# Projections, softmax bounds and modulation rows of an adaLN block become filler of its first attention tile, and the ternary weights move later

## The chip, the cores and the metric

The kernel runs on all 8 cores of one Trainium2 chip, one batch element to a core. The cores don't exchange anything. The metric is the device time of the slowest core, in microseconds (us), and lower is better. TensorE is called PE, VectorE DVE, ScalarE ACT, GpSimd POOL and the queue of SyncE SP. Each engine takes its own instructions in order, and they wait for one another through semaphores.

## The reference

One layer on x of 2048 tokens by 1024 channels per core:

```python
mod = (silu(c) @ wmod).reshape(B, 6, 1, -1)
sa, ca, ga, sb, cb, gb = (mod[:, i] for i in range(6))
ga, gb = [(2 * (g >= 0) - 1) * maximum(abs(g), 0.25) for g in (ga, gb)]
h = layernorm(x) * (1 + ca) + sa
x = x + ga * attn(h, Wq, Wk, Wv, Wo)      # below
h = layernorm(x) * (1 + cb) + sb
x = x + gb * ffn(h)                       # below

# attn: 16 pairs of heads, head size 32, values 64 wide
q, k = rope(x @ Wq) * 32 ** -0.5, rope(x @ Wk)
probs = softmax(q @ k.T)
w = probs[:, :, 0] - lam * probs[:, :, 1]
a = w @ v;  a = a * rsqrt(mean(a * a) + 1e-5) * subln_g * (1 - lambda_init)
return a @ Wo

# ffn: weights (1024 by 4096, three of them) and activations quantised
weight_quant(w) = clip(round(w / s), -1, 1) * s, with s = mean(abs(w))
act_quant(x)    = clip(round(x * t), -128, 127) / t, with t = 127 / max(abs(x)) per token
return bitlinear(silu(bitlinear(x, w_gate)) * bitlinear(x, w_up), w_down)
```

A ternary weight needs the mean of the whole matrix first, so each of the three 16 MB matrices is read twice: once to be summed, once to be made ternary.

## The kernel before, in words

**Preparation.** Four token blocks of 512 are layernormed into h (bf16, channels on partitions), with the squares and the affine step on ACT and the rest on DVE and POOL. PE makes 32 value tiles (L696) between them, and 12 blocks of the modulation vector: 4 as columns (`mod`, b < 4, shift and scale of the first norm), 8 as rows broadcast to all partitions (b of 4 to 11). Then come 64 projection tiles of 8 matmuls (L735): 32 for queries, 32 for keys. DVE rotates each out of PSUM with three operations (L1120 to L1122), POOL adds the halves into `qo` (L580), ACT squares it (L950), PE sums the squares (L707), and SP stores the tile to HBM. Beside it the gate and up weights are read in 32 pieces of 1 MB into the place of x, and ACT sums them (L956). From the largest norms comes one bound for each head (`mneg`), which the softmax subtracts.

**Attention.** There are 512 steps, 8 to a pair of heads, 16 pairs to a query tile of 512 tokens, 4 tiles. A step is: four score matmuls into `pb0` and `pb1`, two exponentials of 128x1024 on ACT (L966, L968), 16 value matmuls (L791). After 8 steps DVE normalises the pair (L1174 to L1181), and POOL takes the difference of the two softmaxes and its square (L589, L591). After two pairs POOL takes an inverse root (L601) and PE turns the tile ("AT").

**Filler.** `_schedule` lays the other work into the steps, by a list of lines in order of rank, a cost for each piece and a room of 2.45 in a step. "O" is the output projection of 128 tokens, "G", "U" and "D" are gate, up and down, "XT" and "PT" are turns, "WS" is the sum of weights across partitions. A piece of 4 matmuls of 512 columns costs 1.0. The first filler matmuls stand at step 134, and the line ends at step 631. In steps below 514 the filler has two PSUM banks, `pv1` and `pm`, and a piece's bank is free again when its reader has read it (`take`, `fread`).

**Weight pieces.** `wpiece` and `wstep` put 68 pieces of 1 MB at steps 4 + 2n: 32 ternary ones of gate and up straight into SBUF (`wgr`, `wur`), 4 of the output weights, 16 sums of down, 16 ternary ones of down that go to HBM (`wdq`). POOL issues the load of piece n + 2 one step after DVE has used piece n (`load_w`, two buffers `wfp`), and DVE works on them in its own order (`weight_piece`, L1071, L1075, L1084). The gates (`gates`, about ten DVE operations on 128x1024) stand at step 9.

## Time and profile before

| | us |
|---|---|
| runs | 2328.95, 2244.72, 2252.96 |
| median | 2252.96 |
| profiled execution, time | 2251.85 |
| its span (slowest core) | 2250.8 |
| spans of the 8 cores | 2223.3 to 2250.8 |
| first exponential starts | 419.26 |
| PE, DVE, ACT, POOL busy | 1787.7, 1200.9, 1329.0, 386.9 |
| HBM read, written | 271.00 MB, 25.23 MB |

The span runs from the first to the last instruction of a core, and the time of the execution is a little more. Busy times are sums over the span: an engine can be idle on average and still set the pace of one stage. The rows on which the prediction rests follow after the change.

### The profile page before, as it was taken

The page shows a single profiled execution, that of the slowest core. Times are in us where ns is not written, and L with a number is a line of the kernel's source. Part 1 is how long each engine was busy: PE and PEld are TensorE (multiplying, and loading weights), DVE is VectorE, ACT ScalarE, POOL GpSimd, SP SyncE. Part 2 cuts the span into 40 slices and gives each one's busy share as a digit, 9 for nine tenths or more (in the row PEclk, how much of TensorE's full clock was granted, in tenths as well). Part 3 has the DMA queues.
Part 4 walks back from the last instruction along what each step waited for, and adds up shares of the span by engine and source line. Part 5 has one row for each costly group of instructions (what it writes and reads, how often), then busy time and mean ns, then how long its engine had stood idle before and what let it go on. Part 6 is the DMA issues. An engine that isn't in the chain of part 4 may idle for free.

```text
span 2250.8 us, 43160 instructions; the slowest of 8 cores (2223.3 to 2250.8 us)
## 1 busy us (share of the span) xinstructions
PE 1787.7 (79%) x15432; PEld 906.5 (40%) x15432; DVE 1200.9 (53%) x1914; ACT 1329.0 (59%) x1398; POOL 386.9 (17%) x452
## 2 busy tenths in 40 slices
PE   2458588567677668898989888898998889878997
PEld 0123133233344334444444444444444444434443
DVE  4352388477655675555433555544255554436673
ACT  2333356667677656677778766777877677631110
POOL 2132356122222321001101110110110011010000
PEclk8688799555555579899986999998699999869999
DMA  9969988456677761032241043233103223402324
GB/s 199 184 71 144 220 261 261 141 173 216 200 222 234 254 188 57 25 119 71 83 118 37 25 126 88 76 103 118 37 25 118 86 71 117 118 1 71 99 85 140
DMA packets 114934, 280.15 MB, mean 124 GB/s; under 512 B 12840, under 2 KB 49960, under 8 KB 106280
## 3 DMA queue, kind: packets, MB, share of 16 engines
q1 hardware_dynamic: 78840, 149.46, 23.7%
q0 software_dynamic: 35888, 127.93, 21.2%
q8 instruction: 130, 2.13, 0.4%
q14 instruction: 76, 0.62, 0.1%
HBM read 271.00 MB, written 25.23 MB: 132 GB/s over the span
## 4 chain that ended last, share of the span: by engine, by line
PE 45%; DMA 18%; DVE 17%; issue 11%; POOL 4%; ACT 3%; DVEq 1%; SPq 1%; POOLq 0%; ACTq 0%
PE pv L805 7%; PE pm L805 7%; PE pvz L791 7%; DMA wfp<-wd 5%; PE pm L819 5%; PE pb L771 4%; DMA qd<-qo 3%; PE pb L805 3%; DMA wmb<-wmod 2%; DMA kd<-qo 2%; DMA wfp<-wu 2%; ACT eB L968 2%; POOL yr L601 2%; DMA wds<-wdq 2%; PE pv L819 1%
## 5 line engine op out<-in xcount | busy, mean ns | idle before, releaser
L966 ACT ACTIVATE eA<-pb,mneg 128x1024 bf16<-128x1024 f32 x512 | 571.6, 1116 | 398.2 <-PE pb L772 389.6
L968 ACT ACTIVATE eB<-pb,mneg 128x1024 bf16<-128x1024 f32 x512 | 567.9, 1109 | 34.2 <-PE pb L778 34.0
L791 PE MATMUL pvz<-vv,eA 128*128 128x65 bf16 x4096 | 252.8, 214 | 103.9 <-DVE nrm L1181 103.4
L791 PEld LDWEIGHTS pvz<-vv,eA 128*128 128x128 bf16 x4096 | 208.4, 110 | 263.8 <-issue 210.7
L771 PE MATMUL pb<-qq,kk 32*128 32x512 bf16 x512 | 238.4, 466 | 44.7 <-ACT eA L966 12.7
L777 PE MATMUL pb<-qq,kk 32*128 32x512 bf16 x512 | 238.8, 466 | 33.6 <-ACT eB L968 33.2
L791 PE MATMUL pvz<-vv,eB 128*128 128x65 bf16 x4096 | 254.5, 214 | 0.0
L778 PE MATMUL pb<-qq,kk 32*128 32x512 bf16 x512 | 242.4, 473 | 0.0
L772 PE MATMUL pb<-qq,kk 32*128 32x512 bf16 x512 | 242.2, 473 | 0.0
L589 POOL TENSOR_TENSOR dif<-nrm 128x256 f32<-128x256 f32 x64 | 54.4, 849 | 950.5 <-DVE nrm L1181 950.5
L791 PEld LDWEIGHTS pvz<-vv,eB 128*128 128x128 bf16 x4096 | 202.3, 112 | 0.0
L819 PE MATMUL pm<-wds,pT 128*128 128x512 fp8e4 x608 | 157.9, 395 | 6.1 <-DMA wds<-wdq 4.3
L805 PE MATMUL pv<-wur,xq 128*128 128x512 fp8e4 x488 | 121.9, 392 | 7.1 <-DVE pr L1274 6.9
L805 PE MATMUL pm<-wgr,xq 128*128 128x512 fp8e4 x448 | 111.0, 389 | 2.4 <-DVE pr L1274 1.7
L580 POOL TENSOR_TENSOR qo<-t1r,t2r 128x512 bf16<-128x512 f32 x64 | 81.2, 1270 | 95.3 <-DVE t2r L1122 36.4
L950 ACT ACTIVATE sqb<-qo 128x512 bf16<-128x512 bf16 x64 | 40.1, 627 | 96.2 <-POOL qo L580 95.9
L1075 DVE TENSOR_SCALAR wgt<-wfp,hcol 128x2048 bf16<-128x2048 f32 x48 | 63.4, 1320 | 61.0 <-DMA wfp<-wd 26.3
L1285 DVE TENSOR_REDUCE rmx<-pr 128x1 f32<-128x512 f32 x128 | 87.8, 686 | 15.1 <-DVE pr L1281 3.7
L979 ACT ACTIVATE pr<-pb,gsc 128x512 f32<-128x512 f32 x16 | 11.0, 689 | 139.2 <-PE pb L805 139.2
L805 PE MATMUL pv<-wgr,xq 128*128 128x512 fp8e4 x384 | 92.9, 386 | 0.0
L1120 DVE TENSOR_TENSOR t1r<-pb,s_costab 128x512 f32<-128x512 f32 x64 | 44.3, 692 | 87.3 <-PE pb L735 58.3
L1315 DVE TENSOR_SCALAR pT<-pv 128x512 bf16<-128x512 f32 x80 | 55.3, 691 | 66.1 <-PE pv L862 66.1
(232 smaller groups left out, 2799.1 us busy)
## 6 DMA issues: line engine op xcount, KB each, us to landing
wds<-wdq SPq DMA_DIRECT2D x128, 512.0 KB, 4.1
wfp<-wd POOLq DMA_DIRECT2D x32, 1024.0 KB, 7.7
vv<-vd SPq DMA_DIRECT2D x64, 260.0 KB, 3.8
xt<-wg POOLq DMA_DIRECT2D x16, 1024.0 KB, 9.7
xt<-wu POOLq DMA_DIRECT2D x16, 1024.0 KB, 8.4
kk<-kd SPq DMA_DIRECT2D x128, 128.0 KB, 2.8
wfp<-wg POOLq DMA_DIRECT2D x16, 1024.0 KB, 5.9
wfp<-wu POOLq DMA_DIRECT2D x16, 1024.0 KB, 6.6
```

The lines of the kernel that those rows point to most:

```text
L580: g.tensor_tensor(qo[m % 4][:], t1r[m % 2][:], t2r[m % 2][:], ALU.add).then_inc(sm("qo_set"), 1)
L771: t.matmul(pb0[:, 0:512], k[0:32, ks], q[0:32, :], start=True, stop=True, tile_position=(0, 0))
L772: t.matmul(pb0[:, 512:1024], k[64:96, ks], q[64:96, :], start=True, stop=True, tile_position=(64, 0)).then_inc(sm("sc_a"), 1)
L777: t.matmul(pb1[:, 0:512], k[32:64, ks], q[32:64, :], start=True, stop=True, tile_position=(32, 0))
L778: t.matmul(pb1[:, 512:1024], k[96:128, ks], q[96:128, :], start=True, stop=True, tile_position=(96, 0)).then_inc(sm("sc_b"), 1)
L791: ins = t.matmul(pvz[:, o:o + VW], e[:, 512 * h + 128 * c:512 * h + 128 * (c + 1)], va, start=(j == 0 and h == 0 and c == 0), stop=(j == 7 ...
L805: ins = t.matmul(b, xq[:, 128 * kc:128 * (kc + 1)], w[:, INNER * kc + 512 * ib:INNER * kc + 512 * (ib + 1)], start=(kc == 0), stop=(kc == 7))
L819: ins = t.matmul(b, pT[c % 2][:, 128 * ic:128 * (ic + 1)], wds[q % NWD][:, 512 * (ic % 8):512 * (ic % 8 + 1)], start=(ic == 0), stop=(ic = ...
L966: s_.activation(eA[s % 2][:], pb0[:], AF.Exp, scale=float(SCAL), bias=mneg[:, 2 * p:2 * p + 1]).then_inc(sm("exp_a"), 1)
L968: s_.activation(eB[s % 2][:], pb1[:], AF.Exp, scale=float(SCAL), bias=mneg[:, 2 * p + 1:2 * p + 2]).then_inc(sm("exp_b"), 1)
L1075: v.tensor_scalar(wgt[:], x[:], hcol[:, w:w + 1], None, ALU.is_gt).then_inc(sm("w_gt"), 1)
L1285: v.reduce_max(rmx[t % 2][:, ib:ib + 1], p[:], axis=AX.X, apply_absolute_value=True).then_inc(sm("p_max"), 1)
```

## The change

- Ahead of attention stay the four blocks of h, 4 of 12 blocks of the modulation vector, the value tiles of half of the heads (16, `wv` in two halves) and the 8 projection tiles of the first two pairs ("duo" 0), with their bounds.
- 56 projection tiles ("P"), 16 value tiles ("V"), 8 modulation rows ("R"), and for each further duo two norm matmul groups ("NM") and one spread ("NB") become filler of steps 0 to 95. `PACE` holds the line of projections to 1.9 units a step. Projections go duo by duo, keys first.
- POOL makes the squares of the projections (`sqb`), which ACT made. A group of four squares is reused after the norm matmuls of the group before it. Bounds are made per duo (`norm_max`, `bound_max`, `bound`), and ACT waits for a duo's bound at every 16th step of the first tile.
- The rows are loaded one by one into one buffer (`wmb0`), each after the matmuls of the one before.
- There are 100 weight pieces instead of 68. The 32 sums of gate and up come first, on DVE, then 32 ternary pieces of gate and up, which now go to HBM (`wgq`, `wuq`) since h still holds their place, and are loaded back in 16 loads of 0.5 MB (`load_res`) from step 95 on. Then the 4 output pieces (steps 136 to 142), the 16 sums (147 to 171) and the 16 ternary pieces of down (172 to 196). The gates stand at step 116.
- "O" starts at step 143 (134 before), "G" at 158 (144), "D" at 206 (180). The line still ends at step 631. SBUF is laid out anew in five regions for this.

```diff
+COST = {... "P": 1.0, "V": 1.0, "R": 1.0, "NM": 0.9, "NB": 0.1}
+NSUM, NWO, NWC = 32, 4, 100
+PACE = 1.9
+FFN_AT = 158
+DOWN_AT = 206
+def wstep(n):
+    return 2 + (21 * n) // 10 if n < 68 else 147 + (8 * (n - 68)) // 5
...
-    lines = (turns, sums, outs, lead, stream)
+    lines = (turns, sums, norms, outs, lead, proj, stream)
+    held = lambda line: line is proj and s >= 9 and credit <= 0
...
+        def load_row(b):
+            g.wait_ge(sm("mod_mm"), b)
+            g.dma_start(wmb0[:].rearrange("p (k c) -> p k c", k=8), ...).then_inc(sm("row_in"), 16)
+        def rotate(m):
             g.wait_ge(sm("rope_step"), 3 * m + 3)
...
             g.tensor_tensor(qo[m % 4][:], t1r[m % 2][:], t2r[m % 2][:], ALU.add).then_inc(sm("qo_set"), 1)
+            g.wait_ge(sm("qo_set"), m + 1)
+            if m >= 4:
+                g.wait_ge(sm("norm_mm"), m // 4)
+            g.tensor_tensor(sqb[m % 4][:], qo[m % 4][:], qo[m % 4][:], ALU.mult).then_inc(sm("sq_set"), 1)
...
+            for m in range(8, 64):
+                if s == done[("P", m)]:
+                    rotate(m)
+            for b in range(4, 12):
+                if s == (40 if b == 4 else done[("R", b - 1)] + 1):
+                    load_row(b)
-                if wpiece(n)[0] == "tern" and n >= 52 and s == wstep(n) + 1:
+                if wpiece(n)[0] == "tern" and s == wstep(n) + 1:
                     store_w(n)
```

The queue of PE, from the value matmuls of step 1 on (`vv` values, `eA` and `eB` exponentials, `qq` and `kk` queries and keys), before:

```order
L791 MATMUL pvz<-vv,eA 128x65 x8
L791 MATMUL pvz<-vv,eB 128x65 x8
L771 MATMUL pb<-qq,kk 128x512
L772 MATMUL pb<-qq,kk 128x512
L777 MATMUL pb<-qq,kk 128x512
L778 MATMUL pb<-qq,kk 128x512
```

and now, around step 43 (`wkb`, `wvb` key and value weights, `mdiag` the norms to be spread):

```order
L841 MATMUL pm<-mdiag,c_one 128x32
L810 MATMUL pv<-wvb,h 128x512 x8
L912 MATMUL pvz<-vv,eA 128x65 x8
L912 MATMUL pvz<-vv,eB 128x65 x8
L892 MATMUL pb<-qq,kk 128x512
L893 MATMUL pb<-qq,kk 128x512
L898 MATMUL pb<-qq,kk 128x512
L899 MATMUL pb<-qq,kk 128x512
L828 MATMUL pm<-h,wkb 128x512 x8
```

Eight matmuls of 512 columns stand in each step where there were none.

The queue of POOL in the first tile, between two differences of head pairs, before:

```order
L589 TENSOR_TENSOR dif<-nrm 128x256 [waits pv_read,attb_set]
L591 TENSOR_TENSOR sqd<-dif 128x256 [waits dif_set]
L595 TENSOR_SCALAR mt<-ssq 128x8 [waits ssq_set]
L601 TENSOR_TENSOR yr<-mt,rtexp 128x8 [waits mt_set]
L611 DMA wfp<-wu 128x2048 [waits w_used] x4
```

and now, near steps 70 to 72 (`wmb` a modulation row, `wgq` ternary gate weights in HBM, `wfp` a weight piece):

```order
L732 DMA wgq<-wqn 128x2048 [waits w_used]
L726 DMA wfp<-wg 128x2048 [waits w_used]
L679 TENSOR_TENSOR qo<-t1r,t2r 128x512 [waits rope_step,qk_stored2,sq_set]
L683 TENSOR_TENSOR sqb<-qo 128x512 [waits qo_set,norm_mm]
L691 TENSOR_TENSOR mp<-mm_1,hexp 128x4 [waits mm_set,mneg_set]
L693 TENSOR_SCALAR mneg<-mp 128x4 [waits mp_set]
L649 DMA wmb<-wmod 128x8x512 [waits mod_mm]
L704 TENSOR_TENSOR dif<-nrm 128x256 [waits pv_read,attb_set]
L706 TENSOR_TENSOR sqd<-dif 128x256 [waits dif_set]
```

The loads of weights and rows and the difference now stand behind squares that wait for PE's norm matmuls.

DVE's queue near step 8 of the first tile now (`t1r`, `t2r` the rotation, `wsp` a weight sum, `nrm` a normalised pair), where before only weight pieces stood between two normalisations:

```order
L1198 TENSOR_REDUCE wsp<-wfp 128x1 [waits w_in0]
L1244 TENSOR_TENSOR t1r<-pm,s_costab 128x512 [waits p_mm,qo_set]
L1245 TENSOR_TENSOR t2r<-pm,s_sintab 64x512
L1246 TENSOR_TENSOR t2r<-pm,s_sintab 64x512
L1318 RECIPROCAL rz<-pvz 128x8 [waits pv_mm]
L1320 TENSOR_SCALAR rz<-rz,nlam 128x4 [waits attn_step]
L1325 TENSOR_TENSOR nrm<-pvz,rz 128x256 [waits attn_step]
```

A rotation waits for POOL (`qo_set`), and a normalisation stands behind both.

## Rows read from the trace of the kernel before

**Rows 1.** The page, its first line.

```profile
span 2250.8 us, 43160 instructions; the slowest of 8 cores (2223.3 to 2250.8 us)
```

**Rows 2.** The page, granted PE clock in tenths, 40 slices of 56 us.

```profile
PEclk8688799555555579899986999998699999869999
```

**Rows 3.** Busy by stage: length, PE, weight loads, DVE, ACT, POOL, clock, DMA share, GB/s.

```profile
0.00:412.00 412.00, 246.64 (x1094) 94.88 (x1094) 213.09 (x311) 169.32 (x245) 149.78 (x146) 0.85 0.88 189
456.00:788.00 332.00, 232.59 (x2270) 129.06 (x2268) 215.85 (x192) 234.00 (x224) 88.33 (x107) 0.50 0.70 220
850.00:1160.00 310.00, 274.96 (x2808) 146.49 (x2808) 160.55 (x311) 222.76 (x225) 29.00 (x38) 0.95 0.28 81
1160.00:1198.00 38.00, 33.27 (x324) 18.45 (x324) 4.74 (x13) 33.59 (x33) 4.52 (x6) 0.50 0.18 50
1994.00:2251.00 257.00, 218.78 (x1076) 101.12 (x1076) 156.81 (x276) 22.12 (x33) 6.31 (x12) 0.92 0.26 86
```

**Rows 4.** First exponential of each step (L966) by stretch: length, busy (count), clock, DMA.

```profile
848.20:1029.40 181.20, 60.28 (x54) 0.91 0.21 65
850.20:1160.00 309.80, 107.17 (x96) 0.95 0.28 81
1160.00:1198.40 38.40, 17.89 (x16) 0.50 0.18 49
```

**Rows 5.** Waits from 456 to 788 us: total, times, longest.

```profile
PE pvz L791 <- DVE nrm L1181: 51.0, 14, 13.7
...
DVE wgt L1075 <- DMA wfp<-wu: 18.5, 13, 2.9
```

**Rows 6.** Weight pieces on DVE: ns min/median/max, first and last start.

```profile
L1084 DVE SCALAR_TENSOR_TENSOR wur<-wfp,nhcol,wgt x16: 2350/2352/2624, 531.5 to 620.5; 128x2048 fp8e4<-128x2048 f32 x16
...
L1071 DVE TENSOR_REDUCE wsp<-wfp x16: 2279/2286/2286, 645.3 to 724.4; 128x1 f32<-128x2048 f32 x16
...
L1084 DVE SCALAR_TENSOR_TENSOR wqn<-wfp,nhcol,wgt x16: 2350/2352/3036, 731.0 to 840.9; 128x2048 fp8e4<-128x2048 f32 x16
...
L1066 DVE TENSOR_TENSOR wob<-wfp,garow x4: 2291/2292/2705, 623.7 to 639.3; 128x2048 bf16<-128x2048 f32 x4
```

**Rows 7.** Timeline, POOL's last query tile, ACT's first exponential: start, length.

```profile
399.45 1.26 POOL L580 TENSOR_TENSOR qo<-t1r,t2r 128x512 bf16<-128x512 f32 x1 [0.88 <-DVE t2r L1122]
...
419.26 1.12 ACT L966 ACTIVATE eA<-pb,mneg 128x1024 bf16<-128x1024 f32 x1
```

**Rows 8.** Timeline, ACT, second and third block of the layernorm.

```profile
74.87 5.77 ACT L908 ACTIVATE h<-xt,modc,capl 128x512 bf16<-128x512 f32 x8 [10.30 <-DVE xt L1042]
...
110.16 4.27 ACT L894 ACTIVATE xs<-xt 128x512 bf16<-128x512 f32 x8
...
128.71 5.76 ACT L908 ACTIVATE h<-xt,modc,capl 128x512 bf16<-128x512 f32 x8 [10.29 <-DVE xt L1042]
```

**Rows 9.** DMA queues: one modulation row (165 to 182 us), then 456 to 788 us.

```profile
q0 software_dynamic: 1040, 1.05, 50.2%
...
wmb<-wmod POOLq DMA_DIRECT2D x2, 1024.0 KB, 11.6
...
q0 software_dynamic: 12417, 60.83, 55.1%
```

**Rows 10.** Groups up to 412 us: one of DVE's three rotation operations.

```profile
L1120 DVE TENSOR_TENSOR t1r<-pb,s_costab 128x512 f32<-128x512 f32 x64 | 44.3, 692 | 87.3 <-PE pb L735 58.3 <-POOL qo L580 27.9
```

**Rows 11.** Timeline, PE, value tiles after a pause and in a run.

```profile
135.09 3.57 PE L696 MATMUL pvz<-wA,h 128*128 128x512 bf16 x8 [14.74 <-ACT v L919]
...
189.22 1.89 PE L696 MATMUL pv<-wA,h 128*128 128x512 bf16 x8
```

**Rows 12.** POOL's square, ternary pieces beside it, then sums: ns min/median/max, first and last.

```profile
L591 POOL TENSOR_TENSOR sqd<-dif x7: 612/1411/2477, 474.2 to 610.2; 128x256 f32<-128x256 f32 x7
...
L591 POOL TENSOR_TENSOR sqd<-dif x4: 612/612/612, 652.7 to 718.2; 128x256 f32<-128x256 f32 x4
```

**Rows 13.** Loads of modulation blocks, all twelve.

```profile
DMA to landing us min/median/max: 10.0/17.5/49.9
```

More of the change, by code:

```diff
@@ L192, in _schedule @@
         used += COST[key[0]]
-        done[key[:3]] = s
+        credit -= COST[key[0]]
+        if key[0] not in PARTS or key[-1] == PARTS[key[0]] - 1:
+            done[name(key)] = s
     return fill
@@ L211, in _emit @@
         for k in fill.get(s, []):
-            key = k[:3] if k[0] in PARTS else k
+            key = name(k)
             if key not in done:
@@ L339, in _emit @@
+    x2 = x2a + [at(s5, "x2_4", [128, D], F32)]
+    wds = [at(s5, f"wds{i}", [128, 4096], FP8) for i in range(NWD)]
+    s5.close()
+    pT, wmb = [pT0, pT1], [wmb0, wmb1]
     base.close()
@@ L361, in _emit @@
     bank_of, before = {}, {}
-    last, shut, nth = {}, {}, 0
+    ahead = {("P", m): bankQ[m % 4] for m in range(8)}
+    ahead.update({("NM", 0): pm[:, :], ("NM", 1): pv0, ("NB", 0): pv1[:, :]})
+    last, shut, nth = {0: ("NB", 0), 1: ("NM", 0)}, {}, 0
     for s in range(last_step + 1):
         for k in fill.get(s, []):
-            key = k[:3] if k[0] in PARTS else k
+            key = name(k)
             nth += 1
@@ L372, in _emit @@
                 last[b], shut[b] = key, None
-            if k[0] not in PARTS or k[3] == PARTS[k[0]] - 1:
+            if k[0] not in PARTS or k[-1] == PARTS[k[0]] - 1:
                 shut[bank_of[key]] = nth
     def fb(key):
-        return ring8[bank_of[key]]
+        return ahead[key] if key in ahead else ring8[bank_of[key]]
     def fread(key):
@@ L466, in load_qkv @@
                 y.wait_ge(sm("pv_mm"), 8 * (n - 1))
+            if n == 0:
+                y.wait_ge(sm("h_set"), 32)
+            if n < NPAIR and n % 2 == 0:
+                for i in range(4):
+                    y.wait_ge(sm(f"qk_stored{i}"), 32 * (n // 2 + 1))
+            if n in (0, 8):
+                for i in range(2):
+                    y.wait_ge(sm(f"v_stored{i}"), 32 * (n // 8 + 1))
             p, q, i = n % NPAIR, n // NPAIR, n % 2
@@ L642, in pool_program @@
                 inverse_root(s // 16 - 1)
+            for m in range(8, 64):
+                if s == done[("P", m)]:
+                    rotate(m)
+            for d in range(1, NDUO):
+                if s == done[("NB", d)] + 1:
+                    bound(d)
+            for b in range(4, 12):
+                if s == (40 if b == 4 else done[("R", b - 1)] + 1):
+                    load_row(b)
             for t in range(NT):
@@ L871, in pe_program @@
             if s + 1 < NSTEP:
-                if sum(COST[k[0]] for k in todo) < 1.5:
+                if sum(COST[k[0]] for k in todo) < 1.5 and (s + 1) % 8:
                     scores(s + 1, True, todo)
@@ L936, in act_program @@
         affine(1)
-        v_out(0, 8)
+        for u in range(8):
+            v_out(u)
         squares(2)
@@ L940, in act_program @@
         affine(2)
-        v_out(8, 16)
+        for u in range(8, 12):
+            v_out(u)
         squares(3)
@@ L1087, in weight_sums @@
         def weight_sums(k):
[L1088 to L1089 removed]
+            v.wait_ge(sm("w_used"), 84 if k else 32)
             ws = (0, 1) if k == 0 else (2,)
@@ L1309, in turned_p @@
             v.wait_ge(sm("pt_mm"), NIB * t + ib + 1)
-            if t == 0 and ib == 0:
-                for i in range(2):
-                    v.wait_ge(sm(f"wq_stored{i}"), 16 * 8)
+            if t == 1 and ib == 0:
+                v.wait_ge(sm("w_used"), NWC)
             if t >= 2 and ib == 0:
@@ L1347, in evacuate @@
                 attend(key[1])
+            elif kind == "P" and key[2] == 1:
+                rope(key[1])
+            elif kind == "NM":
+                norm_max(key[1])
+            elif kind == "NB":
+                bound_max(key[1])
         for s in range(end_step + 1):
```

627 lines of the change are left out of this document (352 added, 275 removed).

## The prediction

> **What bounds the kernel now.** I read the spans and the granted clock first [rows 1, 2]. The cores agree within 1.2%, so one core's path can be followed. The profiled execution took 2251.85 us, 1.1 us more than its span and 1.1 us less than the median of 2252.96 us. My sum is made against 2251.85.
>
> The busy time by stage [rows 3] shows four stages. In the first 412 us the DMA engines are 88% busy and TensorE (PE) is 60% busy. This is preparation: layernorm, value, query and key projections, modulation, and 32 MB of weights read only to be summed. Then come 512 attention steps, 128 to each token tile. The first tile, up to 788 us, has no filler. Its PE is granted half the clock (0.50), and 16 steps take about 46 us. The other three tiles carry the output and feed-forward matmuls as filler, at a clock of 0.95, and a tail of 257 us follows.
>
> What a step costs is read from [rows 4]. ScalarE (ACT) runs two exponentials of 1.12 us in each. Without filler a step takes 38.4/16 = 2.40 us. The 96 steps up to 1160 us carry 185 units of filler (one unit is 4 matmuls of 512 columns) and take 309.8/96 = 3.23 us. So a unit costs (3.23 - 2.40)/1.93 = 0.43 us inside a step, while in preparation 8 matmuls, two units, take 1.73 us from start to start [rows 11]. That is the room the change wants.
>
> In the first tile neither ACT nor PE sets the pace. The value matmuls, and the exponentials behind them, wait for VectorE (DVE), which in turn stands in its own queue behind a weight piece that hasn't landed [rows 5]. Pieces come every 89/15 = 5.93 us when ternarised into SBUF, 79.1/15 = 5.27 us when summed, 109.9/15 = 7.33 us when ternarised and stored to HBM, and 15.6/3 = 5.2 us for the output weights [rows 6]. Sixty-eight pieces, two steps apart, make that tile 369 us.
>
> **The change, part by part.**
>
> Start of attention, 419.3 us before [rows 7]. What stays ahead: four layernorm blocks, 16 value tiles (of 32, with one of two halves of the weights) and 8 of 64 projections. The second block of h ends at 80.6 us [rows 8]. The value weights' half is now queued ahead of two modulation loads, which costs about 6 us (one such load keeps the DMA engines busy for 50.2% of 17 us, 8.5 us [rows 9]). So 87 us. Six more value tiles are 12 us, since the modulation matmuls that stood between them are gone: 99. From the squares of a block to its h takes 134.5 - 110.2 = 24.3 us [rows 8], four value tiles then 8.5 us (one at half clock [rows 11]): 123, 132, 156, 164.6. Projection, then rotation on DVE (3 x 0.69 us [rows 10]), then GpSimd (POOL) with the sum of 1.27 us and a square of about 1.25 us (twice the 0.612 of a square of 256 columns [rows 12]): 168.4 plus 8 x 2.6 gives the last query tile at 188. Before, the last one started at 399.5 and the first exponential at 419.3, through store, load and table load [rows 7]. That is 20 us, and 2 more because a value load and two weight pieces are issued into it: **210 us**, 209 earlier. Bounds 197 and 230.
>
> Steps 0 to 56: 57 steps at 2.40 + 0.43 x 2.0 = 3.26 us give 186. DVE needs per step 0.6 rotations of 2.07, a sum of 2.29 every 2.1 steps and 0.3 for attention, 2.65 of 3.26 us. POOL, at 2.5 us per projection tile, 0.4 us of attention and 0.3 us of issuing, needs 2.2. Both fit, but in order. POOL's first square of each group of four waits for the norm matmuls of the group before, and behind it stand the next weight load and the difference of a finished pair, for which DVE and then PE wait. The trace has no such wait. Below it is 0, above one whole step (3.3 us) at each of 8 norm groups, 26 us. I take 17 us, nearer the top, since DVE's queue is 80% full: **203**.
>
> Steps 57 to 91: 65 units, so 35 x 2.40 + 28 = 112 us if nothing else counts. But seven modulation rows are loaded one after the other into one buffer, each issued once the matmuls of the last are done. Alone they land in 11.6 us and in the crowded preparation in 17.5 [rows 9, 13], and mostly three steps, 10 us, are left for that. With 16 + 3 us a round, seven rounds take about 133 us, and the steps outside them 23. The DMA engines say the same: seven rows at 8.5, 17 pieces at 3.0 (55.1% of 332 us for 60.8 MB [rows 9]), 11 stores at 1, and about 29 for query, key and value traffic, 150 us of work. **155**, bounds 119 and 195.
>
> Steps 92 to 142 have no filler and would take 122 us. They hold 21 ternary pieces 2.1 steps apart that are now stored and loaded back, four output pieces, and the gates (about 9 us of DVE, moved here from step 9). A ternary piece lies between 5.93 and 7.33 [rows 6]. Gate and up weights land sooner than down weights, but a reload of 0.5 MB per two pieces comes in. I take 6.9: 145 + 19 + 9 = **173**, bounds 150 and 190.
>
> Steps 143 to 196: 16 sums at 1.6 steps, now beside full filler, 16 x 5.3 + 14 = 99. Then 16 ternary down pieces with store, 7.33 each as before: 117. Together **216**, against 181 now [rows 4], bounds 195 and 235.
>
> So step 197 starts at 210 + 203 + 155 + 173 + 216 = 957 us, against 1029.4 [rows 4]: 72 earlier. The feed-forward filler starts later (step 158, not 144) and leaves 555 units for steps 197 to 511 against 519: 36 x 0.43 = 15.5 us given back. The tail holds 232 units in both, so its 257 us [rows 3] stay. The whole: 2251.85 - 72 + 15 = **2195 us**.
>
> One cost I put at nothing: the squares go from ACT, where they took 0.63 us, to POOL. In the ternary stretch before, the square of 256 columns took 1.41 us in the median and up to 2.48, but in the stretch of sums 0.612 flat [rows 12]. The 16 tiles projected beside ternary pieces have 32 POOL operations; at 0.8 us more each, 26 us, and POOL's total of about 90 us still lies inside the 100 us of those steps, so it stays covered. If every operation paid 1.87 us more, POOL would need 125 us and the sum would be 2218. The Trainium skill (SBUF — State Buffer, "Who interferes with whom") speaks against this move: a VectorE operation with two SBUF inputs, or in a two-port mode, and a GpSimd operation that reads SBUF exclude each other for a whole instruction, while a reduction never does. By that rule, too, the trace agrees on the sums (0.612 flat), and the sum by its full blocking would be 2218, by the median row 2195.
>
> **The rivals.**
>
> *It overlaps as planned.* The rows hide behind PE, POOL's order costs nothing, and ternary pieces go at 6.2. Then 200 + 186 + 119 + 158 + 197 = 860 to step 197, and 2098 us. For it: DVE and POOL have room on paper. Against it: each stretch of weight pieces in the trace is slower than its DVE work (3.7 us a piece).
>
> *The gain is spent again.* Rows land in 17.5 us and POOL takes a step to issue them: seven rounds at 24 us and the rest make 195 for steps 57 to 91. With ternary pieces at 7.3 (+8) and 3.7 us in steps 0 to 56 (+8) the whole is 2251, no change. For it: the 17.5 was seen while DMA was 90% busy, as it will be there. Against it: that median includes loads queued behind 4 MB of others.
>
> *Slower: PE stays at half clock in the filled first tile.* Each wait for DVE, POOL or a row lets PE stand, and after a pause the trace shows 8 matmuls at 3.57 instead of 1.89 us [rows 11]. At half clock a step without filler keeps PE busy for 33.3/16 = 2.08 us [rows 3], and 8 filler matmuls add 3.4: 5.5 us a step. Steps 0 to 56 would take 314 (+111), 57 to 91 183 (+28): 2334 us. For it: the unfilled first tile runs at 0.50 with PE 70% busy. Against it: filled steps run at 0.95, and a step bound by PE leaves it no pause, so it should recover. The gain is lost once some 40% of these steps run so, and slower than 2298 needs three quarters.
>
> **How the numbers follow.** A measurement of this kernel can tell 2% from no change, 2208 and 2298 us. My forecast, with its own range of 2150 to 2240, gets 0.54, of which 0.36 lies under 2208. The full overlap gets 0.17, the spent gain 0.20 (0.17 within 2%, 0.03 above), and the half clock 0.09 (0.08 above). Faster 0.53, same 0.36, slower 0.11. The bounds of the terms, not all at once, give 2130 below. Above, most of the spent gain is taken in, to 2270, and the half clock is left out.
>
> **What would show it.** First exponential near 210 us. Steps 0 to 56 at a clock over 0.9 and 3.3 to 3.7 us each. PE or PE's queue waiting for modulation-row loads some 5 us at a time, seven times, with DMA above 85% busy there. Steps 92 to 142 at a clock near 0.5, with gaps of about 7 us between ternary pieces. Step 197 near 957 us, and a difference of about +15 us from there to the end. Wrong would be: a start after 230, filled steps of 4.5 us or more, or rows that never make PE wait. The sum hangs most on the stretch 57 to 91 and on the pace of stored ternary pieces.

## The result: slower by 3%, and the profile after

The changed kernel took 2319.69 us (median of 4 runs, 2311.99 to 2326.72) against 2252.96 us for the kernel before beside it. The ratio is 1.0305, 95% interval 1.0242 to 1.0369. I had predicted 2195 us and a range up to 2270, so the sign was wrong as well. The profiled execution took 2326.72 us on its slowest core. In some executions the cores of one die run at a lower granted clock and the time is some per cent longer; every time and ratio given here is of the other executions.

The first two rows of the page after, span and granted clock, answer to [rows 1, 2]:

```profile
span 2325.7 us, 43373 instructions; the slowest of 8 cores (2294.5 to 2325.7 us)
...
PEclk9668988876855578786999999999599999869888
```

Next the busy time by stage, cut at the starts of steps 0, 57, 92, 143 and 197 of that core, in the columns of [rows 3]:

```profile
0.00:204.30 204.30, 77.79 (x400) 31.29 (x400) 91.98 (x128) 57.91 (x94) 65.05 (x62) 0.77 0.58 118
204.30:429.70 225.40, 168.31 (x1566) 84.81 (x1566) 151.32 (x183) 129.31 (x130) 105.53 (x113) 0.88 0.64 179
429.70:638.30 208.60, 117.28 (x980) 57.65 (x981) 123.32 (x145) 78.53 (x78) 97.66 (x98) 0.75 0.61 160
638.30:824.20 185.90, 103.78 (x1042) 57.77 (x1040) 116.58 (x109) 106.46 (x104) 57.00 (x73) 0.51 0.77 251
824.20:1067.20 243.00, 160.06 (x1468) 83.50 (x1468) 175.12 (x222) 124.63 (x126) 61.14 (x76) 0.79 0.55 176
1067.20:2049.00 981.80, 871.45 (x8906) 465.85 (x8905) 480.14 (x921) 711.26 (x709) 101.65 (x134) 0.92 0.30 89
```

The preparation ends at 204 us as planned. In the next four stretches no engine is busy for more than 75% of the time, and the DMA engines for no more than 77%: in the third row TensorE (PE) is busy for 117 of 209 us, VectorE (DVE) for 123, GpSimd (POOL) for 98, and the DMA engines 61%. Each of them waits for another, in a fixed order.

The waits in steps 57 to 91 (total, times, longest):

```profile
POOL qo L679 <- DVE t2r L1246: 77.1, 12, 16.1
...
DVE t1r L1244 <- PE pv L828: 25.9, 5, 15.4
PE pv L802 <- DMA wmb<-wmod: 25.8, 3, 12.7
PE pm L802 <- DMA wmb<-wmod: 24.0, 2, 14.0
```

POOL waits for DVE's rotation, DVE for PE's projection, and PE for a modulation row's load. The 49.8 us of the last two rows are the head of that chain.

The table gives all runs by stretch, in us. Each number is the median over the eight cores of one profiled execution, of the distance between the starts of the first exponentials of the steps named (the slowest core alone differs from it by a few us, but by 24 us in the tail of the changed kernel). The last column is the median time of the slowest core over all executions, so it is not the sum of its row. Differences in the text are taken before rounding.

| kernel | to step 0 | 0-56 | 57-91 | 92-142 | 143-196 | 197-511 | tail | time |
|---|---|---|---|---|---|---|---|---|
| before | 415 | 165 | 96 | 163 | 182 | 962 | 258 | 2253.0 |
| my forecast | 210 | 203 | 155 | 173 | 216 | 978 | 257 | 2195 |
| changed | 201 | 228 | 210 | 186 | 243 | 981 | 254 | 2319.7 |
| e1 rows once | 201 | 232 | 169 | 186 | 245 | 981 | 256 | 2272.5 |
| e2 rows in prep | 213 | 223 | 172 | 176 | 242 | 979 | 254 | 2278.8 |
| e3 eight squares | 201 | 223 | 206 | 185 | 245 | 978 | 254 | 2307.2 |
| e4 rows spread | 200 | 229 | 179 | 186 | 244 | 980 | 256 | 2286.6 |
| e5 light vector | 200 | 219 | 200 | 163 | 201 | 978 | 254 | 2229.0 |
| e6 light pieces | 199 | 201 | 195 | 131 | 183 | 978 | 255 | 2153.9 |
| e7 late stores | 200 | 229 | 211 | 188 | 244 | 980 | 253 | 2318.6 |
| e8 rows, squares, stores | 208 | 223 | 169 | 181 | 245 | 980 | 253 | 2271.6 |
| e9 sums first | 209 | 256 | 187 | 195 | 203 | 979 | 254 | 2300.6 |
| e10 sums first, faster | 209 | 288 | 185 | 190 | 192 | 979 | 255 | 2310.5 |
| e11 sums first, slow fill | 208 | 256 | 177 | 203 | 203 | 977 | 256 | 2289.5 |
| e12 sums first, early load | 207 | 236 | 164 | 212 | 203 | 978 | 254 | 2269.8 |
| e13 early load | 207 | 216 | 162 | 177 | 250 | 981 | 255 | 2261.4 |
| e14 early load, slow fill | 208 | 238 | 156 | 218 | 203 | 978 | 254 | 2262.9 |
| e15 repaced | 207 | 217 | 193 | 169 | 244 | 981 | 254 | 2278.7 |
| e16 repaced, slow fill | 208 | 218 | 176 | 178 | 242 | 981 | 257 | 2272.1 |
| e17 before, early load | 416 | 166 | 96 | 161 | 183 | 961 | 258 | 2247.9 |
| e18 changed, early load | 201 | 222 | 204 | 184 | 243 | 980 | 254 | 2299.2 |

The change saved 214 us ahead of step 0 and spent 63, 114, 23, 61 and 19 us in the five stretches behind it.

### The profile page after: what moved, and what is told of

Its sections match the earlier page's. It is cut to its first block, busy times and chain, and to the rows that moved or that the text cites. A ratio compares the mean times of both kernels' runs of the same rounds, so it can differ in the third digit from the quotient of the medians.

```text
span 2325.7 us, 43373 instructions; the slowest of 8 cores (2294.5 to 2325.7 us)
## 1 busy us (share of the span) xinstructions
PE 1740.4 (75%) x15446; PEld 888.3 (38%) x15446; DVE 1296.0 (56%) x1981; ACT 1231.2 (53%) x1269; POOL 494.3 (21%) x566
## 3 DMA queue, kind: packets, MB, share of 16 engines
HBM read 279.46 MB, written 33.62 MB: 135 GB/s over the span
## 4 chain that ended last, share of the span: by engine, by line
PE 49%; DVE 16%; DMA 14%; issue 13%; POOL 4%; ACT 3%; SPq 1%; DVEq 1%; POOLq 0%; ACTq 0%
PE pv L926 7%; PE pvz L912 7%; PE pm L926 7%; PE pm L940 5%; PE pb L892 5%; DMA wmb<-wmod 3%; DMA wfp<-wu 3%; PE pb L926 3%; DMA wfp<-wg 2%; ACT eB L1092 2%; POOL yr L716 2%; PE pb L940 1%; DMA wds<-wdq 1%; PE pvz L926 1%; DVE wgt L1202 1%
## 5 line engine op out<-in xcount | busy, mean ns | idle before, releaser
L912 PE MATMUL pvz<-vv,eA 128*128 128x65 bf16 x4096 | 239.2, 207 | 104.5 <-DVE nrm L1325 102.7
L892 PE MATMUL pb<-qq,kk 32*128 32x512 bf16 x512 | 221.2, 432 | 83.6 <-DMA vv<-vd 31.3
L912 PE MATMUL pvz<-vv,eB 128*128 128x65 bf16 x4096 | 239.0, 207 | 0.0
L898 PE MATMUL pb<-qq,kk 32*128 32x512 bf16 x512 | 224.2, 438 | 17.5 <-ACT eB L1092 17.5
L704 POOL TENSOR_TENSOR dif<-nrm 128x256 f32<-128x256 f32 x64 | 52.5, 820 | 848.6 <-DVE nrm L1325 848.5
L899 PE MATMUL pb<-qq,kk 32*128 32x512 bf16 x512 | 225.9, 441 | 0.0
L893 PE MATMUL pb<-qq,kk 32*128 32x512 bf16 x512 | 225.1, 440 | 0.0
L912 PEld LDWEIGHTS pvz<-vv,eB 128*128 128x128 bf16 x4096 | 187.9, 107 | 0.0
L940 PE MATMUL pm<-wds,pT 128*128 128x512 fp8e4 x672 | 174.6, 396 | 6.2 <-DMA wds<-wdq 3.9
L1198 DVE TENSOR_REDUCE wsp<-wfp 128x1 f32<-128x2048 f32 x48 | 109.5, 2282 | 37.6 <-DMA wfp<-wu 14.4
L1207 DVE SCALAR_TENSOR_TENSOR wqn<-wfp,nhcol,wgt 128x2048 fp8e4<-128x2048 f32 x48 | 118.0, 2458 | 8.3 <-DVE wgt L1202 8.0
L926 PE MATMUL pv<-wgr,xq 128*128 128x512 fp8e4 x424 | 107.7, 396 | 16.1 <-DVE pr L1418 16.1
L926 PE MATMUL pm<-wur,xq 128*128 128x512 fp8e4 x376 | 96.8, 400 | 0.7 <-DVE pr L1418 0.5
L1429 DVE TENSOR_REDUCE small<-pr 128x1 f32<-128x512 f32 x128 | 87.8, 686 | 14.4 <-DVE pr L1425 2.8
```

Source lines behind the costliest of these rows:

```text
L892: t.matmul(pb0[:, 0:512], k[0:32, ks], q[0:32, :], start=True, stop=True, tile_position=(0, 0))
L893: t.matmul(pb0[:, 512:1024], k[64:96, ks], q[64:96, :], start=True, stop=True, tile_position=(64, 0)).then_inc(sm("sc_a"), 1)
L898: t.matmul(pb1[:, 0:512], k[32:64, ks], q[32:64, :], start=True, stop=True, tile_position=(32, 0))
L899: t.matmul(pb1[:, 512:1024], k[96:128, ks], q[96:128, :], start=True, stop=True, tile_position=(96, 0)).then_inc(sm("sc_b"), 1)
L912: ins = t.matmul(pvz[:, o:o + VW], e[:, 512 * h + 128 * c:512 * h + 128 * (c + 1)], va, start=(j == 0 and h == 0 and c == 0), stop=(j == 7 ...
L926: ins = t.matmul(b, xq[:, 128 * kc:128 * (kc + 1)], w[:, INNER * kc + 512 * ib:INNER * kc + 512 * (ib + 1)], start=(kc == 0), stop=(kc == 7))
```

## The experiments

### The modulation rows: e1, e2, e4

e1 loads row 4 alone and multiplies it eight times. The seven other loads are left out, and those rows hold wrong values.

```
 def load_row(b):
+    if b > 4:
+        return
     g.wait_ge(sm("mod_mm"), b)
...
-    t.wait_ge(sm("row_in"), 16 * (b - 3))
+    t.wait_ge(sm("row_in"), 16)
```

> The change with the modulation rows' weights loaded once: row 4's megabyte is loaded, and all eight rows of the first tile multiply it, so that seven loads of 1 MB (rows 5 to 11) are left out and those rows hold wrong values. Theory 1 (the first tile is late because rows 4 to 11 come one after another through one buffer, TensorE stands before them in its fixed order, and each load shares the DMA with the weight pieces): the about 50 us that TensorE waits for rows between steps 57 and 91 go, and some of the excess beside them; step 92 comes 50 to 70 us earlier than in the changed kernel (638), and the time is 2250 to 2275. Theory 2 (the squares and norms of the filler on GpSimd and VectorE set the pace of those steps): step 92 moves by 15 us at most, and the time stays at 2300 to 2320. Theory 3 (the sixteen-plus-sixteen ternary gate and up pieces, stored and fetched again, set it): as theory 2.

2272.5 us (2269.8 to 2302.3 in three executions), ratio to before 1.0141 (1.0056 to 1.0226). Steps 57 to 91 fell from 210 to 169 us and no other stretch moved by more than 4 us, so theory 1 stands, but with 41 us, short of the 50 to 70. Even with no row to wait for, a step there costs 169/35 = 4.8 us, where my forecast had 3.2 for such steps. PE's largest waits are then for VectorE, and VectorE waits for PE's projections:

```profile
PE pvz L914 <- DVE nrm L1327: 15.7, 4, 6.1
DVE t1r L1246 <- PE pv L830: 11.1, 5, 5.1
DVE t1r L1246 <- PE pm L830: 11.0, 5, 3.5
```

e2 brings rows 4 to 9 back into the preparation, where they alternate between two buffers, and starts row 10's load at step 2. Cuts of the edit:

```
+MOD_AT = {9: 4, 11: 5, 13: 6, 15: 7}
...
+            for b in ((), (4, 5), (6, 7), (8, 9))[ts]:
+                load_mod(b)
...
+                if u in MOD_AT:
+                    mod_prep(MOD_AT[u])
```

> One part of the change undone: rows 4 to 9 are computed in the preparation again, between value projections and queries, as before the change; rows 10 and 11, and all key, query and value filler stay in the first tile. Theory 1 (serial row loads): the preparation takes back 15 to 35 us (six rows of 8 matmuls each and 6 MB of loads), the first tile gives 50 to 60 us: 2270 to 2295. Theory 2 (GpSimd's squares and VectorE's norms) and theory 3 (gate and up pieces): the preparation's loss alone counts, 2335 to 2350.

2278.84 us, 1.0129 (1.0107 to 1.0152): 12 us lost before step 0, 5 won in steps 0 to 56, 38 in steps 57 to 91, 10 in steps 92 to 142. Theory 1 again. Six of the eight rows cost 12 us in the preparation and were worth 53 us outside of it.

e4 leaves all eight rows in the tile, spread out, and starts row 4's load at step 0 (40 in the changed kernel), so each load has over ten steps to land.

```
-            for i, b in enumerate(range(lo, hi)):
-                tiles.insert(3 * i + 2, ("R", b))
+        if d == 6:
+            tiles.insert(4, ("R", 9))
+        tiles.append(("R", d + 3 if d < 6 else d + 4))
```

> The change with rows 4 to 11 spread over the first tile, one behind each pair of heads from the second on (two behind the seventh), and row 4's load started at step 0 in place of step 40. Nothing is left out. Theory 1: each row then has over ten steps, 40 us and more, to land behind the one before, against 10 to 14 us that TensorE waited for each in the changed kernel; nearly all of the 50 us goes, but the transfers stay and still share the DMA: 2265 to 2290, with steps 0 to 56 up to 10 us slower and steps 57 to 91 50 us faster. Theory 2 and theory 3: the work in the tile is the same, 2310 to 2325.

2286.6 us, 1.0156 (1.0132 to 1.0180): 31 us off steps 57 to 91, and about 1 us added in each of two others. The same transfers, spread, cost little. It is the serial chain, not the 7 MB.

The parts of one round can be read from the changed kernel's timeline (start, length, engine and work, idle before), PE's and POOL's rows in order of time:

```profile
461.88 3.57 PE L802 MATMUL pm<-wmb,silb 128*128 128x512 bf16 x8 [13.95 <-DMA wmb<-wmod]
...
472.55 1.04 POOL L683 TENSOR_TENSOR sqb<-qo 128x512 bf16<-128x512 bf16 x1 [0.20 <-POOL qo L679]
473.53 0.96 POOL L649 DMA_DIRECT2D wmb<-wmod  x1
...
483.74 1.87 PE L802 MATMUL pm<-wmb,silb 128*128 128x512 bf16 x4 [10.00 <-DMA wmb<-wmod]
```

The row's matmuls end at 465.4. POOL issues the next load only at 473.5, behind the rotation and the square of the step that follows, which wait for PE and VectorE; the row can be multiplied at 483.7. Over the seven rounds the issue comes 10.2 us after the last matmul in the mean, the next row's first matmul 12.2 us after the issue, and its own matmuls take 3.9 us: 26.3 us a round.

### GpSimd's order: e3, e7

```
-sqb = [... for i in range(4)]
+sqb = [... for i in range(8)]
...
-            if m >= 4:
-                g.wait_ge(sm("norm_mm"), m // 4)
+            if m >= 8:
+                g.wait_ge(sm("norm_mm"), m // 4 - 1)
```

> The change with eight buffers of squares in place of four, so that GpSimd's squares of a key or query piece no longer wait for the norm matmuls of the piece before, but of the one before that. Nothing is left out. Theory 2 (GpSimd and its ring of squares hold up the filler): each of the 14 projections of the first tile gets some 1 to 2 us back, and the time is 2290 to 2305. Theory 1 (row loads) and theory 3 (pieces): no more than 5 us, 2315 to 2322.

2307.2 us, 1.0274 (1.0227 to 1.0321) against 1.0305 for the changed kernel: 7 to 12 us faster, with intervals that overlap, and 8 us by stretches (4 in each of the first two). That lies between the two forecasts. The squares are a small part, and theory 2 falls as the main cause.

e7 stores each ternary piece one step later.

```
-                if wpiece(n)[0] == "tern" and s == wstep(n) + 1:
+                if wpiece(n)[0] == "tern" and s == wstep(n) + 2:
```

> The change with the store of each ternary piece issued one step later in GpSimd's program (in the changed kernel GpSimd waited at such stores 47 to 92 us in a stretch, with the squares and the next piece's load queued behind). Nothing is left out. Theory D (GpSimd's waits at its stores hold up the squares of keys and queries and the loads): 8 to 20 us faster, 2300 to 2312. Theories A to C: GpSimd's waits are only idle time, the next load goes out after the same piece anyway: 2314 to 2325.

2318.6 us, 1.0317 (1.0290 to 1.0344), no change. POOL's long waits at its stores (55.4 us for the down weight between steps 143 and 197) moved to the loads behind them (55.1 us). They were idle time that nobody missed. Theory D fell in this form.

### What the weight pieces cost: e5, e6

Both leave out work, and their results are wrong. e5 lets VectorE read 64 of 2048 columns of 94 pieces; e6 also loads only those. All stores, and the second loads of gate and up, stay. Parts of e5's edit:

```
-                v.reduce_sum(wsp[:, c:c + 1], x[:], ...
+                v.reduce_sum(wsp[:, c:c + 1], x[:, 0:64], ...
...
+            k = 2048 if c < 2 else 64
-            v.tensor_scalar(wgt[:], x[:], ...
+            v.tensor_scalar(wgt[:, 0:k], x[:, 0:k], ...
```

> The change with 94 of its 96 ternary and sum pieces worked by VectorE on 64 of their 2048 columns (two ternary pieces stay whole, the 4 pieces of the output weight too); every load, store and wait stays. The scales and the ternary weights are wrong by it. Theory A (VectorE's 2.3 us for a sum and 3.6 us for a ternary piece, in its fixed order between the key, query and attention work, set the pace): the stretch of steps 143 to 196, where 32 pieces of the down weight now stand beside the filler of the second tile, falls from 243 us to 195 to 210; steps 0 to 56 lose 10 to 25 us, steps 57 to 91 10 to 25 us, and the time is 2225 to 2265. Theory B (TensorE's own work and the turns between TensorE and ScalarE set it): under 12 us in each stretch, 2290 to 2315. Theory C (the pieces' DMA sets it): as B.

> As the kernel with light VectorE pieces, and each of these pieces' loads also cut to 64 of 2048 columns (32 KB in place of 1 MB), so some 94 MB per core less is read; the stores and the second loads of gate and up stay. Theory A: within 10 us of the kernel with light VectorE pieces, since the loads hid behind the work. Theory C (the pieces' DMA takes the time that rows, keys, queries and values need): another 20 to 50 us less than that kernel, most of it in steps 40 to 47 and 57 to 91, where rows 4 to 11 are waited for. Theory B: under 12 us in each stretch against the changed kernel.

e5: 2229.04 us, 0.9912 (0.9878 to 0.9947). e6: 2153.9 us (two executions, 2150.4 and 2157.4), 0.9586 (0.9550 to 0.9623). VectorE's part is 42 us in steps 143 to 196, 23 us in 92 to 142, and 8 and 10 us in the first two stretches, so theory A named the right place. Loading took another 19, 5, 32 and 18 us. These 75 us are more than theory C's 20 to 50, so the bytes are not free, and theory A's "within 10 us" fell. Theory C had named steps 40 to 47 and the rows' stretch. In the first it held (5.6 us a step in e5, 4.1 in e6, 12 us in all), in the second it missed. Windows of e6, steps 57 to 91, 92 to 142 and 143 to 196, in the columns of [rows 3], and its PE's waits in the first of them:

```profile
402.20:598.80 196.60, 115.14 (x980) 56.18 (x979) 86.01 (x146) 78.59 (x79) 87.03 (x96) 0.77 0.43 92
598.80:729.60 130.80, 105.61 (x1042) 58.35 (x1040) 46.82 (x106) 106.01 (x104) 46.17 (x72) 0.52 0.61 195
729.60:914.60 185.00, 150.36 (x1468) 80.03 (x1468) 99.38 (x222) 123.81 (x126) 46.06 (x76) 0.83 0.19 57
```

```profile
PE pm L803 <- DMA wmb<-wmod: 30.9, 4, 15.4
PE pv L803 <- DMA wmb<-wmod: 21.6, 3, 11.9
```

With the DMA engines at 43% the rows still made PE wait 52.5 us (49.8 in the changed kernel). Their loads landed in 9.4 to 11.3 us there, in the median of each core, and in 9.6 to 10.9 us in the changed kernel. So the traffic of the pieces did not delay the rows' landing; their sequence made PE wait. In the third window, with almost nothing of the pieces worked or loaded, the filled steps cost 185/54 = 3.4 us, what they cost before [rows 4]. The 61 us that the change added there are the 32 down pieces: their VectorE work 42, their loads 18.

### The order of the pieces, and the load that is issued late: e9 to e14

If VectorE's work is dear late and cheap early, sums should move forward. e8 first joined three edits (e2, e3, e7).

> Three edits together: rows 4 to 9 in the preparation, eight buffers of squares, stores one step later. Nothing is left out. If the parts add up (41 us and 5 us measured, and 0 to 15 us for the stores): 2260 to 2275, still above the 2251 of the kernel before. If the later stores or the squares count only once the rows are out of the way (theory D behind theory 1): below 2260.

2271.6 us, 1.0109 (1.0086 to 1.0132): the parts add up, 48 us for 41, 7 to 12 and 1. On it, e9 does all 48 sums first and leaves 3 steps to each ternary down piece (1.6 before); e10 does the sums faster. e9's edit, beside the renumbering of the pieces:

```
-    return 2 + (21 * n) // 10 if n < 68 else 147 + (8 * (n - 68)) // 5
+    return 2 + 8 * n // 5 if n < 48 else 79 + 9 * (n - 48) // 5 if n < 84 else 145 + 3 * (n - 84)
```

> As the kernel with rows 4 to 9 in the preparation, eight squares' buffers and stores a step later, and with the weight pieces in another order: the 16 sums of the down weight follow the 32 of gate and up (48 sums in steps 2 to 77, one per 1.6 steps), then come the 32 ternary gate and up pieces and the output weight (steps 79 to 142, one per 1.8) and the 16 ternary down pieces (steps 145 to 190, one per 3 steps). Nothing is left out. Theory A by its measured prices (whole VectorE work of a piece cost 42 us / 32 pieces = 1.3 us in steps 143 to 196, 23 us / 24 = 1.0 us in 92 to 142, 19 us / 44 = 0.4 us in steps 0 to 91): 16 sums move from the dear stretch to the cheap one, so steps 143 to 196 fall by 15 to 30 us and the first 92 steps rise by 5 to 12 us: 2250 to 2262. Theory C (the DMA of the pieces is what costs): 16 MB more in the first 92 steps, where keys, queries and values are stored and loaded, takes back all of it: 2268 to 2285.

> The same order of pieces with the 48 sums in steps 2 to 67 (one per 1.4 steps) and the next 36 pieces in steps 70 to 140 (one per 2). Theory A (VectorE's time is cheap in steps 0 to 56): within 6 us of the kernel with sums first, either side. Theory C (a load per 1.4 steps leaves too little DMA for keys and values): 8 us or more slower than it, in steps 0 to 56.

e9: 2300.62 us, 1.0213 (1.0141 to 1.0286). e10: 2310.5 us, 1.0255 (1.0195 to 1.0316). The late stretch gained 42 us, more than hoped, but the first lost 33, and 66 in e10, and steps 57 to 142 another 32. Both outcomes were on theory C's side (e9 even beyond its 2285). VectorE's waits from 210 to 460 us, e9:

```profile
DVE wsp L1219 <- DMA wfp<-wu: 32.5, 8, 8.1
DVE wsp L1219 <- DMA wfp<-wg: 22.9, 5, 10.0
```

But its DMA engines were only 67% busy in this window and a load landed in 7.2 to 7.7 us. The changed kernel's timeline around step 10 shows why a piece can be late all the same:

```profile
241.29 2.29 DVE L1198 TENSOR_REDUCE wsp<-wfp 128x1 f32<-128x2048 f32 x1
...
246.11 2.28 DVE L1198 TENSOR_REDUCE wsp<-wfp 128x1 f32<-128x2048 f32 x1
...
256.28 2.29 DVE L1198 TENSOR_REDUCE wsp<-wfp 128x1 f32<-128x2048 f32 x1 [2.36 <-DMA wfp<-wg]
...
249.82 0.59 POOL L726 DMA_DIRECT2D wfp<-wg  x1
...
255.08 0.59 POOL L726 DMA_DIRECT2D wfp<-wg  x1
```

The sum that ends at 243.58 frees a buffer, but the load into it is issued at 249.82, since it stands one step later in POOL's program, behind the rotations and squares that come before. There are two buffers, so this lag lies in the cycle of a piece: 4.9 us in the median of steps 0 to 60, 7.6 us for the first ternary pieces. That made theory E, and a small edit:

```
-                if n >= 2 and s == wstep(n - 2) + 1:
+                if n >= 2 and s == wstep(n - 2):
                     load_w(n)
```

> As the kernel with sums first, but GpSimd issues each piece's load in the step of the piece whose buffer it takes, not one step later (there the issue came 4.8 us after that piece's end in steps 0 to 56, and VectorE waited 55 us for loads). Nothing is left out. Theory E (with two buffers the cycle of issue lag, 7.3 us of landing and work is too long for 1.6 steps; the DMA itself, 67% busy, has room): steps 0 to 56 fall from 255 us to 222 to 240, and the time to 2255 to 2280. Theory C (the DMA has no more to give): loads land later by what they are issued earlier, 250 us or more in those steps, 2292 to 2305.

> The same early issue of loads in the kernel with rows 4 to 9 in the preparation, eight squares' buffers and later stores (pieces in the changed kernel's order). Theory E: VectorE waited some 22 us for loads in steps 0 to 56 there, of which half goes, and steps 92 to 142 do not change, where the lag is already 0.6 us: 2258 to 2268. Theory C: 2270 to 2276.

e12 is e9 with it: 2269.8 us, 1.0104 (1.0043 to 1.0165), 31 us less: steps 0 to 56 from 256 to 236 us, steps 57 to 91 23 less, steps 92 to 142 17 more. e13 is e8 with it: 2261.4 us, 1.0066 (1.0042 to 1.0090), 10 us faster than e8, 13 us in the first two stretches. With it the lag in steps 0 to 56 falls to 0.6 us in both. In e12's timeline the load follows the sum at once:

```profile
244.95 2.29 DVE L1219 TENSOR_REDUCE wsp<-wfp 128x1 f32<-128x2048 f32 x1 [7.65 <-DMA wfp<-wg]
...
247.80 0.59 POOL L726 DMA_DIRECT2D wfp<-wg  x1 [7.12 <-DVE wsp L1219]
```

and the same waits of VectorE, 210 to 440 us, fall from 55 to 22 us:

```profile
DVE wsp L1219 <- DMA wfp<-wu: 13.3, 4, 4.9
DVE wsp L1219 <- DMA wfp<-wg: 8.7, 2, 7.7
```

Loads landed sooner, not later (6.6 us), though more was moved per us (212 GB/s for 186). So theory E explains 20 of e9's 33 us there, and theory C, that the DMA has no more to give, is out for them. The other 13 us stay open. e11 and e14 are e9 and e12 with a smaller filler budget from step 64 on.

> The same order of pieces as in the kernel with sums first, and the filler's budget lowered from 1.9 to 1.4 units a step from step 64 on, so that the last key and query projection ends at step 91 in place of 84. Nothing is left out. Theory B (each step costs its filler's TensorE time, wherever it stands): 0 to 3 us. Theory A (steps cost the most where projections and ternary pieces stand together, since VectorE then waits for TensorE and TensorE for VectorE): 5 to 10 us faster than sums first.

> Sums first, early loads and the filler's budget at 1.4 from step 64 on. Nothing is left out. The slower fill was worth 2 to 9 us beside sums first; by theory E it is 2250 to 2272 here, the fastest of those that leave nothing out; by theory C 2283 to 2297.

e11: 2289.5 us, 1.0165 (1.0105 to 1.0225); e14: 2262.9 us, 1.0060 (1.0039 to 1.0081). Steps 57 to 91 fell by 10 and 8 us, steps 92 to 142 took 8 and 6 of it back. In time that is 11 and 7 us faster, by the sum of the core medians 3 us faster and 2 slower, so it decides nothing between theories A and B.

### Where the lag sat, and pacing once more: e15 to e18

> The kernel before with one edit: GpSimd issues the load of a weight piece in the step of the piece whose buffer it takes, not one step later. Nothing is left out. Its VectorE waited 18.5 us for loads in 332 us of the first tile. Theory E holds for it too, with fewer pieces per step (one per 2): 5 to 12 us faster, 2238 to 2246. The rival, that its first tile is bound by the turns between ScalarE and TensorE: within 3 us of the kernel before.

> The changed kernel with that edit alone, rows and squares as in it. Nothing is left out. Theory E (the issue lag there was 5 us in steps 0 to 66 and 8 us in steps 67 to 91): 10 to 20 us faster, 2298 to 2310, all of it in steps 0 to 91. If the rows' loads hide it (TensorE waits for them in steps 57 to 91 whatever the pieces do): 3 to 8 us.

e17: 2247.9 us, 0.9993 (0.9970 to 1.0016), no change. My expectation missed, for a reason that the trace before shows: there was no lag to take away. POOL stood at the load and waited for VectorE, and issued it 0.56 us after the piece in the median of the first tile, as it does in e17:

```profile
572.95 2.35 DVE L1084 SCALAR_TENSOR_TENSOR wur<-wfp,nhcol,wgt 128x2048 fp8e4<-128x2048 f32 x1
...
575.86 0.53 POOL L611 DMA_DIRECT2D wfp<-wu  x1 [4.55 <-DVE wur L1084]
```

The step in the program was the same. It costs nothing where POOL is idle and its queue holds little else, and 5 us and more where rotations and squares stand ahead. So e17 does not test theory E. e18: 2299.2 us, 1.0212 (1.0162 to 1.0262), 20 us under the changed kernel, as expected in size; on core medians 12 of it are in steps 0 to 91.

e15 paces e13's pieces by the cheapest stretch.

```
+    return (2 + 21 * n // 10 if n < 27 else 58 + 8 * (n - 27) // 5 if n < 49 else 94 + 13 * (n - 49) // 5 if n < 68
+            else 147 + 8 * (n - 68) // 5)
```

> As the kernel with rows 4 to 9 in the preparation, eight squares' buffers, later stores and early loads, with the first 68 pieces paced otherwise: 27 in steps 2 to 56 as there, 22 in steps 58 to 91 (17 there), 19 in steps 94 to 140 (24 there). Nothing is left out. Theory E (steps 92 to 142 take the pieces' own 7.4 us each, steps 57 to 91 the filler's time, beside which 22 pieces of 7.4 us just fit in 162 us): steps 92 to 142 fall from 177 us to 145 to 160, steps 57 to 91 rise by up to 8, and the time is 2240 to 2255. Theory C (bytes cost the same wherever they stand): 2258 to 2266.

> The repaced kernel with the filler's budget at 1.4 units a step from step 64 on. Nothing is left out. With sums first that took 8 us off steps 57 to 91 and gave 6 back in steps 92 to 142; theory E expects 0 to 6 us faster than the repaced kernel, since steps 92 to 142 are lighter now; the rival, that a step costs the sum of what stands in it, expects no change within 2 us.

e16 is e15 with the filler's budget at 1.4 from step 64 on.

e15: 2278.7 us, 1.0118 (1.0070 to 1.0167), 17 us slower than e13 and outside both forecasts: 5 pieces fewer in steps 92 to 142 gave 8 us, and 5 more in steps 57 to 91 cost 31. So the 7.4 us a piece there is no fixed rate of the pieces. e16: 2272.09 us, 1.0092 (1.0064 to 1.0119), 7 us under e15, where 0 to 6 was expected. VectorE's longest wait in steps 57 to 91 of e15:

```profile
DVE wqn L1231 <- DMA wgq<-wqn: 22.2, 5, 9.9
```

It waited for stores of earlier ternary pieces out of their two buffers. In e13, which has the same later store at 2.1 steps a piece, no such wait stands in this stretch. How much of the 31 us these 22 make was not tried apart.

No version that leaves nothing out beat the kernel before. The nearest, e13 and e14, stay 0.7% and 0.6% above it.

## Why the prediction was wrong, step by step

- **First exponential: right, a little long.** 204.3 us on the profiled core and 201 in the median, for 210. POOL began the last query tile at 192.0 us, not 188, and from there it took 12 us, not 22. The row below answers to [rows 7]; a square took 1.04 us, not 1.25.

```profile
204.29 1.11 ACT L1090 ACTIVATE eA<-pb,mneg 128x1024 bf16<-128x1024 f32 x1
```

- **Steps 0 to 56, 203 forecast, 228 measured.** The mechanism (orders that wait for one another) was named, its price of 17 us over full overlap was too small by 25. e18 shows 6 of them to be the issue lag of the loads. e6, almost without pieces, needs 201, 15 over the 186 of full overlap: that is what the filler costs of itself, and it is near my term. The other 27 are the pieces beside it, 8 by VectorE's work and 19 by their loads, for which the sum had no term. Of these 19, 12 are in steps 40 to 47, where row 4's load met those of keys, queries and values: 5.5 us a step in the changed kernel, 4.1 in e6, and 4.4 in e2, which has all pieces but no row's load there.
- **Steps 57 to 91, 155 forecast, 210 measured: the step that failed.** I charged "16 + 3 us a round", the landing and the matmuls. A round took 26.3, since POOL issues a load 10.2 us after the last row's matmuls. Seven rounds at 7 us more are 51 of the 55. I had counted the waits at POOL's head for the squares and not for the load. But the right price of a round would not have saved the forecast. With the rows' loads gone (e1) the stretch still takes 169 us, and my term for it, 112 "if nothing else counts", was 57 short: rotations, squares and normalisations wait for one another there, at 4.8 us a step. No run tells the parts of that. The rival "the gain is spent again" had a round of 24 us, from a landing of 17.5 us and one step of POOL for the issue, and 195 us for the stretch. The issue came even later than it said and the landing took 10.5, so its number was near, in part by luck. My second argument was the 150 us of DMA work. The DMA engines were 61% busy, not above 85%: such a sum bounds a stretch from below only.
- **Steps 92 to 142, 173 forecast, 186 measured.** Gate and up pieces, now stored, started every (807.4 - 656.9)/20 = 7.5 us, where I had taken 6.9 from between the two paces of [rows 6]. That is the 13 us.
- **Steps 143 to 196, 216 forecast, 243 measured.** I took the paces of [rows 6], 5.3 and 7.33 us, from a tile without filler, with 14 us on top for the filler beside the sums and none beside the down pieces. With filler the sums came every 6.36 us, 102 us for my 99, and the down pieces every 8.33, 133 for 117. That is 19 of the 27. The mechanism (pieces set the pace) was right, as e5 and e6 show, and the size wrong: the pace of the down pieces was carried over from a tile without filler.
- **Steps 197 to 511: right.** +18 us on the profiled cores for +15.5.
- **The tail: 254 us in the median, as forecast;** the profiled core alone needed 277, at a clock of 0.83 in place of 0.92 [rows 3]. Core 3 had the same (269 us at 0.84), the other six 253 to 258 us at 0.93 or more. In e1's trace cores 4 and 5 had it, and in the other changed kernels no core. No run here says why.
- **Squares moved to POOL, costed at nothing: held as to size.** Beside ternary pieces their median rose from 1.04 to 1.32 us and the longest to 2.84:

```profile
L683 POOL TENSOR_TENSOR sqb<-qo x32: 1038/1039/1316, 214.6 to 428.8; 128x512 bf16<-128x512 bf16 x32
...
L683 POOL TENSOR_TENSOR sqb<-qo x13: 1038/1316/2842, 518.2 to 637.4; 128x512 bf16<-128x512 bf16 x13
```

  The Trainium skill (SBUF — State Buffer, "Who interferes with whom") says that a VectorE operation with two SBUF inputs contends with a GpSimd operation that reads SBUF, and on trn2 a reduction never does. The trace agrees: 1.04 us beside sums, 1.32 beside ternary pieces. The 13 squares and 12 sums of halves took 1.60 and 1.64 us in the mean, against 1.05 and 1.27 before, 12 us in all: less than the 26 I had counted, covered or not, and a small part of a 55 us miss.
- **The half clock:** the clock was 0.88 in steps 0 to 56 and 0.75 in 57 to 91, so that rival came in part. e1 has the same matmuls in steps 57 to 91 and waits for no row; it took 41 us less, and its clock rose to 0.82 (first line, core 4). On its core 6 the clock was only 0.71, and the stretch took 171 us all the same (second line):

```profile
428.50:596.90 168.40, 117.76 (x980) 57.91 (x981) 123.66 (x145) 78.41 (x78) 90.67 (x90) 0.82 0.48 152
...
442.70:613.90 171.20, 122.20 (x962) 60.01 (x979) 123.33 (x145) 78.65 (x79) 90.76 (x88) 0.71 0.47 149
```

So the waits lowered the clock, and the lower clock added little there. In e3's trace it came with more: two cores at 0.68 and 0.69 took 222 and 210 us for the stretch, the others 202 to 209 at 0.75 to 0.77.

The sum of the misses over the median core is 25 + 55 + 13 + 27 + 3 less 9 and 3, 111 us; the forecast of 2195 and these give 2306. The profiled execution took 2327, and the 24 us that its slowest core lost in the tail are about the rest.

## What to carry to other kernels

Before work is moved beside other work, write down the cycle of each ring it uses, with the step in which the load is **issued** and by whom, not only the landing: an issue one step late in a queue with other work ahead cost 5 to 10 us a turn here, and 0.6 us in the kernel before, where that queue was empty. A lag read from the trace before says nothing of the lag in the fuller queue. A serial chain (one buffer, one consumer in a fixed order) is priced per round and spread out until the round fits between its uses; the bytes and the mean DMA share did not show it here. And a pace measured where an engine was alone isn't the pace beside filler: sums went from 5.3 to 6.4 us each, ternary pieces from 7.3 to 8.3.
